# Set-up and both first layers joined to the main block, recurrent weights turned later, first graph product in three passes

**Profiler page.** The page is one execution under the profiler, slowest core; times in us unless marked ns, Lnnn a source line. Parts: engine busy times, 40 slices in busy tenths (PEclk is TensorE's granted clock), DMA queues, the critical chain, the costliest instruction groups (busy, mean ns, idle before and its releaser), DMA issues.

```text
span 665.6 us, 11712 instructions
## 1 busy us (share of the span) xinstructions
PE 614.6 (92%) x3790; PEld 523.5 (79%) x3790; DVE 507.6 (76%) x1360; ACT 473.6 (71%) x869; POOL 248.2 (37%) x319
## 2 busy tenths in 40 slices
PE   6987958999999998989989999999997999899994
PEld 5974428999978886867768999997776888678894
DVE  3975875888755556879777888878698988748995
ACT  3875845899874458777876777666568999665765
POOL 4123307998920003344444333333265766300000
PEclk9998987999999998999989999999998899899998
DMA  5541001111000000000000000000000000001122
GB/s 145 164 132 32 0 16 49 55 58 49 2 1 1 1 1 1 0 0 0 0 1 1 0 1 1 1 0 1 1 0 1 2 6 5 11 7 56 55 74 80
DMA packets 32782, 16.90 MB, mean 25 GB/s; under 512 B 1964, under 2 KB 32728, under 8 KB 32728
## 3 DMA queue, kind: packets, MB, share of 16 engines
q1 hardware_dynamic: 31672, 15.69, 8.1%
q10 hardware_dynamic: 1056, 0.52, 0.3%
HBM read 11.76 MB, written 4.46 MB: 24 GB/s over the span
## 4 chain that ended last, share of the span: by engine, by line
PE 60%; DVE 13%; ACT 6%; issue 4%; POOL 2%; DMA 0%; DVEq 0%; ACTq 0%; SPq 0%; POOLq 0%
PE banks L1276 24%; PE banks L935 6%; PE banks L1586 3%; DVE G L1325 3%; PE banks L1468 2%; PE banks L1060 2%; DVE S_c L1347 2%; PE banks L1599 2%; PE banks L1041 2%; PE banks L1457 2%; PE banks L925 2%; PE banks L927 2%; PE banks L926 2%; PE banks L1050 2%; PE banks L1034 2%
## 5 line engine op out<-in xcount | busy, mean ns | idle before, releaser
L1286 ACT ACTIVATE G<-banks,lstm_b 128x512 f32<-128x512 f32 (+1 forms) x252 | 154.3, 635 | 55.4 <-PE banks L1276 44.6
L1276 PE MATMUL banks<-T_hi,WT_hi 128*128 128x512 f32 (+2 forms) x252 | 96.6, 383 | 12.8 <-POOL T_lo L1250 10.5
L1250 POOL TENSOR_TENSOR T_lo<-G,T_hi 128x512 f32 (+2 forms) x36 | 49.5, 1376 | 130.0 <-DVE T_hi L1328 130.0
L1276 PE MATMUL banks<-T_lo,WT_hi 128*128 128x512 f32 (+2 forms) x252 | 95.4, 378 | 0.0
L1276 PE MATMUL banks<-T_hi,WT_lo 128*128 128x512 f32 (+2 forms) x252 | 95.3, 378 | 0.0
L1253 POOL TENSOR_TENSOR S_lo<-G,S_hi 128x512 fp32r<-128x512 f32 (+1 forms) x36 | 46.1, 1281 | 75.9 <-DVE S_hi L1330 75.9
L1276 PEld LDWEIGHTS banks<-T_hi,WT_hi 128*128 128x128 f32 x252 | 48.3, 192 | 23.2 <-issue 9.9
L1325 DVE TENSOR_TENSOR G<-G 128x512 f32<-128x512 f32 (+1 forms) x72 | 47.1, 655 | 14.4 <-ACT G L1292 13.5
L143 DVE BATCH_NORM_STATS2 n_st<-z 128x6 f32<-128x128 f32 x256 | 55.9, 281 | 2.2
L1276 PEld LDWEIGHTS banks<-T_hi,WT_lo 128*128 128x128 f32 x252 | 48.4, 192 | 8.6
L1276 PEld LDWEIGHTS banks<-T_lo,WT_hi 128*128 128x128 f32 x252 | 48.4, 192 | 7.6
(11 more groups left out here) (232 smaller groups left out, 1578.0 us busy)
## 6 DMA issues: line engine op xcount, KB each, us to landing
xs_c<-in_x_dram SPq DMA_DIRECT2D x16, 256.0 KB, 2.7
out_dram<-os_ SPq DMA_DIRECT2D x16, 256.0 KB, 2.3
xs_a<-in_x_dram SPq DMA_DIRECT2D x14, 256.0 KB, 3.1
Wn<-in_L_gnn_Wih_dram SPq DMA_DIRECT2D x4, 256.0 KB, 3.4
score_rows<-sT SPq DMA_DIRECT2D x64, 4.0 KB
Wn<-in_L_gnn_Whh_dram SPq DMA_DIRECT2D x3, 256.0 KB, 2.7
xs_a<-in_x_dram ACTq DMA_DIRECT2D x2, 256.0 KB, 3.7
eT<-score_rows SPq DMA_DIRECT2D x2, 128.0 KB, 2.0
```

The lines of the kernel that those rows point to most:

```text
L1250: pool.tensor_tensor(ts.windows(H_lo), h.rearrange("p (w b) -> p w b", b=GB), ts.windows(H_hi).bitcast(F32), ALU.subtract).then_inc(lo_don ...
L1276: ins = pe.matmul(cols(ts.banks[g], ts), w, h, start=(i == 0), stop=(i == len(parts) - 1))
L1286: act.activation(cols(G[:, ts.slot, g, :], ts), cols(ts.banks[g], ts), ACT.Tanh if g == G_ else ACT.Sigmoid, bias=lstm_b[:, 4 * ts.pi + g: ...
```

**Timings so far.**

| | us |
|---|---|
| median of 3 runs | 668.14 |
| lowest, highest | 666.86, 668.46 |
| profiled execution, its own time | 667.29 |
| its span in the profile | 665.6 |
| PE (TensorE) busy | 614.6 (92%) |
| DVE (VectorE) busy | 507.6 (76%) |
| ACT (ScalarE) busy | 473.6 (71%) |
| POOL (GpSimd) busy | 248.2 (37%) |

**Task.**

```python
def reference(x, adj, ...):                      # x: 64 x 128 x 128, adj: 128 x 128, float32
    x = layernorm(x + L0(x, adj, W1, b1, g1, be1, W2, b2, g2, be2))
    x = layernorm(x + L1(x, W, adj, bias))
    x = layernorm(x + L2(x, adj, Wg0, bg0, Wg1, bg1, Wih, Whh, bih, bhh))
    return layernorm(x + L3(x, W_lin, W_val, a, W_out, adj, src, dst))

def L0(...):                                     # "hidden layer" and "layer two"
    A_norm = A + eye(n)
    deg = A_norm.sum(0) + A_norm.sum(1) - diagonal(A_norm)
    A_hat = A_norm * rsqrt(deg)[:, None] * rsqrt(deg)[None, :]
    agg = einsum('nm,bmd->bnd', A_hat, features).reshape(-1, d)
    h = relu(batchnorm(agg @ W1.T + b1, g1, be1))     # statistics over all 8192 rows
    return batchnorm(h @ W2.T + b2, g2, be2)          # again over all rows

def L1(...):                                     # "convolution"
    h = einsum('bjf,kfo->kbjo', x, W)
    return diag(adj) @ h[0] + triu(adj, 1) @ h[1] + tril(adj, -1) @ h[2] + bias

def L2(...):                                     # "graph layers", then the "recurrence"
    h = relu(einsum('ts,bsh->bth', adj, x @ Wg0 + bg0))
    h = relu(einsum('ts,bsh->bth', adj, h @ Wg1 + bg1))
    for p in 1..4: an LSTM over windows of p rows of h (Wih[p-1], Whh[p-1]);
                   its last state replaces the window's last row
    return h

def L3(...): attention over 256 edges (src, dst), with W_lin, W_val, a, W_out

```

**Patch.** Set-up, hidden layer and layer two become parts of the one block, with all their loops unrolled. x has four places in the hidden layer instead of two. The seven parts of the recurrent weights are loaded after the last mix of the hidden layer; TensorE turns them after its last product of layer two, into five banks; ScalarE copies them whole into WT, and POOL splits them into halves during the graph layers (WT lies in the place of WT_lo). The two normalizations of the hidden layer are one set of instructions. The picked rows of the adjacency are copied later, and POOL waits for them. The first product of the graph layers uses halves of Wg0 (split by POOL) and of the mixed x (high half by ScalarE, low half by VectorE), in three passes; the stages behind it come one turn later.

```diff
@@ -22,7 +22,8 @@
 HR = 32
 BH = TB * HEADS
 SKIPS = 4
-STEPS = 4
+PARTS = 2 * SKIPS - 1
+X_SLOTS = 4
 GROUPS = 4
 GB = NB // GROUPS
...
+        WT_hi = sb("WT_hi", [P, PARTS, 4 * P], F32R)
+        with Scope(nc) as sc:
+            WT = sc.sb("WT", [P, PARTS, 4 * P])
+        WT_lo = sb("WT_lo", [P, PARTS, 4 * P], F32R)
...
-                    def lstm_weights(k):
-                        if k >= 2:
-                            sp.wait_ge(part_ps, k + 1)
-                        w = Wih[k:k + 1] if k < SKIPS else Whh[k - SKIPS + 1:k - SKIPS + 2]
-                        sp.dma_start(Wn[:, k, :, :], w.rearrange("p (g r) d -> r (p g) d", r=P)).then_inc(lw_in[k % 2], 16)
...
-                    def load(t, s, j, at):
-                        if late(t):
-                            sp.wait_ge(mix_done, t - 1)
-                            load_x(sp, xs, x_in, t, s)
-                    pipeline(sp, NT, [(0, load), (0, at_tiles({k + (3 if k >= 2 else 2): lambda k=k: lstm_weights(k) for k in range(2 * SKIPS - 1)})),
-                                      (0, at_tiles({10: later_weights}))], straight=12)
...
-                        if part >= 2:
-                            pe.wait_ge(part_used, part - 1)
-                        bank = pLW[part % 2]
...
-                        else:
-                            pe.wait_ge(lw_in[part % 2], 16 * (part // 2))
-                            for g in range(4):
-                                ins = pe.transpose(bank[:, P * g:P * g + P], Wn[:, part - 2, g, :], ident[:, :])
-                        ins.then_inc(part_ps, 1)
...
-                    pipeline(pe, NT, [(0, mix), (0, turn_weights), (1, hidden)], straight=12)
...
-                    def lstm_high(t, s, j, at):
-                        part = turned_at(t)
-                        if part is not None and part >= 2:
-                            act.wait_ge(part_ps, part + 1)
-                            act.copy(WT_hi[:, part - 2, :], pLW[part % 2][:, :]).then_inc(lw_hi, 1)
...
-                            dve.wait_ge(lw_hi, part - 1)
-                            dve.tensor_tensor(WT_lo[:, part - 2, :], bank[:, :], WT_hi[:, part - 2, :].bitcast(F32),
-                                              ALU.subtract).then_inc(part_used, 1)
...
-                    for k in range(2):
-                        batchnorm(dve, root_done, var_done, link, st1[:, k, :, :], mv1[:, k, :], aff1[:, k, :],
-                                  vec[:, V_G1 + k:V_G1 + k + 1], vec[:, V_BE1 + k:V_BE1 + k + 1], k)
...
+        def affine(dve, link, mv, aff, gamma, beta, aff_ok):
+
+            link(dve.reciprocal(aff[:, :, 1], aff[:, :, 0]))
+            link(dve.tensor_tensor(aff[:, :, 2], gamma, aff[:, :, 1], ALU.mult))
+            link(dve.tensor_tensor(aff[:, :, 1], mv[:, :, 0], aff[:, :, 2], ALU.mult))
+            dve.tensor_tensor(aff[:, :, 3], beta, aff[:, :, 1], ALU.subtract).then_inc(aff_ok, 1)
+
...
+            def first_x(act):
+                for t in range(2):
+                    load_x(act, xs_a[:, t], x_in_a[t], t)
...
+                def load(t, s, j, at):
+                    if t >= X_SLOTS:
+                        sp.wait_ge(mix_done, t - X_SLOTS + 1)
+                    if t >= 2:
+                        load_x(sp, xs_a[:, t % X_SLOTS], x_in_a[t % X_SLOTS], t)
+
+                def edges(t, s, j, at):
+                    if t == 3:
+                        for i, v in enumerate((src, dst)):
+                            sp.dma_start(idx_col_i[:, i, :], v.rearrange("(c p) -> p c", p=P), allow_slow_non_contiguous=True).then_inc(idx_in, 16)
+                            sp.dma_start(idx_row_i[:, i, :], v.rearrange("(o e) -> o e", o=1).broadcast_to([P, NE])).then_inc(idx_in, 16)
...
+                in_turns(NT, [(0, load), (0, edges), (0, small_weights)])
...
+                sp.wait_ge(mix_done, NT)
+                for k in range(PARTS):
+                    w = Wih[k:k + 1] if k < SKIPS else Whh[k - SKIPS + 1:k - SKIPS + 2]
+                    sp.dma_start(Wn[:, k, :, :], w.rearrange("p (g r) d -> r (p g) d", r=P)).then_inc(lw_in, 16)
...
+                in_turns(NT, [(0, mix), (1, hidden)])
+
+                pe.wait_ge(turned_in, 16 * 4)
+                for i, w in enumerate((W2n[:, 0:P], W2n[:, P:2 * P], Wlin_n[:, :], Wval_n[:, :])):
+                    ins = pe.transpose(BANK[6][:, P * i:P * i + P], w, ident[:, :])
+                ins.then_inc(turned_ps, 1)
+
...
+                act.wait_ge(var_done, 2)
+                act.activation(aff1[:, :, 0], mv1[:, :, 1], ACT.Sqrt, bias=eps[:, 0:1]).then_inc(root_done, 1)
...
+                in_turns(NT, [(0, low), (2, stats), (0, vectors), (0, count_lower)])
+                dve.wait_ge(stat_done, 2 * NT)
+                for k in range(2):
+                    dve.bn_aggr(mv1[:, k, :], st1[:, k, :, :]).then_inc(var_done, 1)
+                dve.wait_ge(root_done, 1)
+                affine(dve, link, mv1, aff1, vec[:, V_G1:V_G1 + 2], vec[:, V_BE1:V_BE1 + 2], aff1_ok)
+                dve.wait_ge(turned_ps, 1)
+                dve.tensor_copy(W2T[:, :, :].rearrange("p k o -> p (k o)"), BANK[6][:, 0:2 * P]).then_inc(turned_sb, 1)
...
+                pe.wait_ge(lw_in, 16 * PARTS)
+                pe.wait_ge(edges_sb, 1)
+                pe.wait_ge(turned_sb, 3)
+                for part in range(PARTS):
+                    if part >= len(pTurn):
+                        pe.wait_ge(weights_sb, part - len(pTurn) + 1)
+                    for g in range(4):
+                        ins = pe.transpose(pTurn[part % len(pTurn)][:, P * g:P * g + P], Wn[:, part, g, :], ident[:, :])
+                    ins.then_inc(weights_ps, 1)
+
+                pe.wait_ge(src_ok, 1)
+                for c in range(EC):
+                    ins = pe.matmul(pPick[:, P * c:P * c + P], srcT[:, P * c:P * c + P], A_sb[:, :], start=True, stop=True)
+                ins.then_inc(picked_ps, 1)
...
+                def take(part):
+                    act.wait_ge(weights_ps, part + 1)
+                    act.copy(WT[:, part, :], pTurn[part % len(pTurn)][:, :]).then_inc(weights_sb, 1)
+                for part in range(3):
+                    take(part)
+                act.wait_ge(var_done, 1)
+                act.activation(aff2[:, 0:1], mv2[:, 1:2], ACT.Sqrt, bias=eps[:, 0:1]).then_inc(root_done, 1)
+                take(3)
+
+                def take_turned(t, s, j, at):
+                    if t == 1:
+                        for part in range(4, PARTS):
+                            take(part)
+
+                def take_picked(t, s, j, at):
+                    if t == 1:
+                        act.wait_ge(picked_ps, 1)
+                        act.copy(picked_rows[:, :, :], pPick[:, 0:EC * P].rearrange("p (c n) -> p c n", c=EC)).then_inc(picked_sb, 1)
+                return [(0, take_turned)], [(0, take_picked)]
+
...
                 def pick(t, s, j, at):
                     if t == 0:
                         link = Chain(pool, dst_chain)
+                        pool.wait_ge(picked_sb, 1)
                         for c in range(EC):
                             link(pool.tensor_tensor(dst1h[:, c, :], dst1h[:, c, :], picked_rows[:, c, :], ALU.mult))
                 return [(2, apply0), (3, add_bias), (5, apply1), (2, low), (1, pick)]
...
+                    if t == 0:
+                        pe.wait_ge(weights_sb, PARTS)
+                        pe.wait_ge(picked_sb, 1)
...
+                def split(t, s, j, at):
+                    if t < PARTS:
+                        if t == 0:
+                            pool.wait_ge(weights_sb, PARTS)
+                        pool.tensor_copy(WT_hi[:, t, :], WT[:, t, :]).then_inc(high_chain, 1)
+                        pool.wait_ge(high_chain, t + 1)
+                        pool.tensor_tensor(WT_lo[:, t, :], WT[:, t, :], WT_hi[:, t, :].bitcast(F32), ALU.subtract).then_inc(lw_split, 1)
+                return [(5, spread_logs), (6, split)]
...
                     if late(t):
-                        pe.wait_ge(ag_done, t - 1)
+                        pe.wait_ge(agl_done, t - 1)
...
                 def prod1(t, s, j, at):
-                    pe.wait_ge(ag_done, t + 1)
+                    pe.wait_ge(agl_done, t + 1)
                     if late(t):
                         pe.wait_ge(h1p_done, t - 1)
-                    pe.matmul(pH1[s][:, :], Wg0s[:, :], ag[:, s, :], start=True, stop=True).then_inc(g0_done, 1)
+                    pe.matmul(pH1[s][:, :], Wg0_hi[:, :], ag_hi[:, s, :], start=True, stop=False)
+                    pe.matmul(pH1[s][:, :], Wg0_lo[:, :], ag_hi[:, s, :], start=False, stop=False)
+                    pe.matmul(pH1[s][:, :], Wg0_hi[:, :], ag_lo[:, s, :], start=False, stop=True).then_inc(g0_done, 1)
...
-                    act.copy(ag[:, s, :], pAg[s][:, :]).then_inc(ag_done, 1)
+                    act.copy(ag_hi[:, s, :], pAg[s][:, :]).then_inc(ag_done, 1)
...
+                def agg_low(t, s, j, at):
```

(159 more changed lines are left out.)

529 lines of the change are left out of this document (193 added, 336 removed).

**Forecast.** The prediction took TensorE as the limit where the change acts, with idle time at the seams. Its gains, 8.4 + 2.3 + 1 + 2.5 = 14.2 us, led to 654.0 us, range 649 to 660.

**Effect.** Run time went down by 2.3%.

The changed kernel takes 652.93 us, median of 4 runs (651.7 to 653.63). The kernel before, timed beside it, takes 668.3 us (666.86 to 669.37). The ratio is 0.9769, with a 95% interval of 0.9744 to 0.9794: 15.4 us less. The forecast was 654.0 us with a range of 649 to 660.

A forecast was written before the change was run, and what follows sets the result against it.

The forecast's parts named there:

- The hidden layer: Hidden layer: without the weights and with four places for x, statistics end near 47.3 instead of 55.8 us, 8.4 gained.
- the two reasons given: Hidden layer lasts 48.1 us because TensorE also turns the recurrent weights and their loads compete with x.
- The seam behind the hidden layer: From the last statistics to TensorE's next product: joining two normalizations cuts 5.5 us to about 3.2, 2.3 gained.
- The turning of the weights: Moved between layer two and the convolution, where TensorE idles 4.34 us: fits, gains 0.5 us, about that lost at POOL's picking.
- The feared rival: Turned weights and low half late: convolution starts 5 us later, 16 tiles wait 1 us each, 675 us; slower 0.04.
- The clock's 1 us: Convolution's start, clock at 0.50: kept busier, TensorE may hold its clock, worth 0 to 2 us, counted as 1.
- The three passes: Graph layers: one product of 0.86 us becomes three passes of together 0.7, 16 times, 2.5 us gained.

**Why the prediction was right.**

**The hidden layer was the main cause, and its size was nearly right.** The prediction let the last statistics end 8.4 us earlier, because TensorE no longer turns the recurrent weights and x has four places; they end 7.6 us earlier, half of the 15.0 us by which the span became shorter. Of these, 0.8 are an earlier start, which is not settled: in six edits of the changed kernel the first mix begins between 6.72 and 7.49 us. The layer itself takes 41.37 instead of 48.16 us, where about 40 were forecast. Two errors of the sum met there. The tile was quicker than assumed, 2.29 us against 2.4: the 2.4 was read in a stretch of the kernel before in which x still came late, and its undisturbed turn is 2.28 (49.80 - 47.52). But the ends of the layer were longer: the first hidden products ran slowly like the first mixes, and 5.2 us pass from the end of the last mix (42.98) to the end of the statistics (48.14), where 3 were assumed.

**Of the two reasons given, TensorE's transposes hold as stated, and the loads' competition with x does not.** The two traces split the 6.8 us. Transposing the recurrent weights cost 3.0 us (0.43 us in each of seven turns), x that came late 2.6 us, and the transposes of the four small weights in the first three turns 1.1 us, which the prediction left out. With the recurrent weights' work back in the layer and x free to run ahead, the layer's turns took 3.1 us more and the kernel 655.14 us, 2.2 more than the changed one. The traffic of their loads is not what delays x: with these loads issued a second time the kernel took 652.88 us and TensorE never waited for x. Nor are two places enough by themselves: 652.74 us, one wait of 0.2 us. With the weights' work, two places, and each weight load held on x's queue until an earlier part was turned, it took 659.89 us, 7.0 above the changed kernel (8.5 if each is measured against the kernel before in its own series): in the layer's turns 3.1 us of transposes and 3.0 of late x. TensorE then idles 2.5 of 36 us in that layer, where the changed kernel idles 0.01 and the kernel before 1.85. What makes x late there is its turn in the queue of loads: one x was issued at 25.32, 3.0 us after its place was free, behind a weight load and four small ones. In the kernel before, the longest wait, 1.32 us, was for an x behind five loads of other weights, which the change moved behind the layer and which no run put back. So how much of the 2.6 us is due to the four places, to the weights' loads or to the order of those five is not shown.

**The seam behind the hidden layer was read exactly.** From the first aggregate to layer two's first product 2.3 us were forecast; it went from 5.48 to 3.16 us, 1.9 from the joined normalizations and 0.5 from the block's end.

**The turning of the weights fits where it was put.** The 28 transposes run from 78.87 to about 82.1 us, and the convolution's first transpose waits only for the normalized tile, 0.65 us. With the turning taken out there again, the time from layer two's first product to that transpose was the same, 31.86 us against 31.85. The seam gained 0.6 us (0.5 forecast), about half a microsecond of it at the block's end (0.50 us from the normalization's last step to the first activation before, 0.04 now); POOL's picking, which now ends 0.95 us after the shift that it had to apply, gave back 0.5 as forecast. The feared rival, that the turned weights and the low half arrive late, did not come: POOL has split the weights by 198.0 us, 34.5 us before the recurrence begins.

**The clock's 1 us was not there in the profiled run.** The prediction counted 1 us for a convolution that keeps its clock. The granted clock at its start did rise, from 0.50 to 0.64, but from its first transpose to the graph layers' first product it takes 90.5 us, before 89.9. The term was not empty everywhere: with two places for x and with the doubled traffic the granted clock there was 0.74, it rose during the first split mixes, and the stretch took 89.1 and 89.3 us. Layer two began at full clock in the profiled run, which shortened it by 1.45 us, but that isn't the change's: of the six edits two began it at full clock and four at the lower one, behind the same normalization. From layer two's first product to the graph layers' it took 123.84 us before, 122.36 after, 122.68 and 122.87 with two places and doubled traffic, 124.32 with one pass for the first graph product.

**The three passes gave what the rows said.** 2.5 us were forecast; the stretch became 2.7 us shorter (58.85 instead of 61.51 us), and with the one plain product put back it took 61.85 us and the kernel 656.01, 3.1 more.

**What stays open, and what was luck.** From the recurrence on, where nothing was changed, the span is 0.9 us shorter (418.97 to 418.06). The six edits show 417.8 to 418.7, and of the kernel before there is one profile; whether the change has a part in it was not tried. In the profiles the forecast sum of 14.2 us came out at 15.0 with the clock's term empty and the hidden layer 0.8 short, and with layer two's 1.45 us and this remainder of 0.9, which were not forecast, in their place. That the total is nearer than its terms is luck; the two largest terms, 7.6 and 2.7 us, and the seam's 2.3 are not.

**What to carry to other kernels.**

Read a loaded stage's excess from a turn that nothing disturbs (here 2.28 us, where an average over 12 us gave 2.4) rather than from busy shares, and then account for every turn: of the 6.8 us by which the hidden layer became shorter, 4.1 were TensorE's own transposes and 2.6 late x. Expect causes to interact: with the weights' work away the second pair of places was worth nothing in the time, and with it there, two places and the order of the loads cost 3.4 us more in the layer. Look at what stands ahead of a load on its queue: the x that TensorE waited for longest was issued behind four or five loads that nothing needed soon. And where TensorE is the limit and the engine that makes the low half has room, three split passes can replace one plain float32 product of 512 columns: here that shortened a turn from 3.53 to 3.37 us.

**What the runs showed of the hardware.**

The granted clock at layer two's start is not settled by the idle time before it. Stretches of 6 us around the start, all engines; the changed kernel:

```profile
50.30:56.30 6.00, 4.97 (x12) 2.30 (x13) 3.04 (x6) 5.91 (x10) 0.84 (x1) 1.00 0.51 143
```

The one with the doubled traffic:

```profile
49.50:55.50 6.00, 4.92 (x8) 2.13 (x9) 1.86 (x4) 4.55 (x7) 0.00 (x0) 0.72 0.47 132
84.10:97.30 13.20, 7.02 (x36) 6.17 (x37) 6.51 (x36) 7.42 (x16) 6.86 (x12) 0.74 0.20 60
```

TensorE idled 1.70 us before the start in both, after the same products, and the granted clock was 1.00 in one and 0.72 in the other. The Trainium skill, "TensorE: Matmul & The Clock Gate", part 1 (The HAM clock gate), says that the monitor's window runs freely and isn't tied to the kernel's start, so that the moment of a change varies from run to run. These profiles fit that, with 0.72 and 1.00 behind the same seam, but they are one profile each of two kernels and don't prove it.

At the convolution's start the granted clock goes with the work ahead of it. Over its first 13.2 us it was 0.64 to 0.74 in the four profiles in which TensorE turns the weights just before and then idles 0.65 us, and 0.50 to 0.53 in the four in which it idles 3.7 to 4.3 us there (the kernel before and the three with the weights' work in the hidden layer). It doesn't go with layer two's start: behind a start at 0.72 it was 0.74 with the doubled traffic and 0.66 with one pass for the first graph product. Where it was 0.74, the lower clock at layer two's start was mostly paid back: the time between layer two and the graph layers differed by 0.5 us only (122.87 and 122.36).
